# Attention with a ternary feed-forward gate: the feed-forward products in float32, its place in the step loop, and the finish by query tile

## The chip, the cores and the metric

The kernel runs on the 8 cores of one Trainium2 chip. Each core takes two of sixteen batches; the cores share nothing. The metric is the device time in microseconds (us) of the slowest core. Before the change it is 64.76 us (median of 3 runs, 64.69 to 64.84).

## The reference

```python
xn = layernorm(x)                        # x: (16, 256, 128) float32
qkv = xn @ w_qkv.T + b_qkv               # 16 heads of 8 features
q, k = rope(q), rope(k)
scores = q @ k.T / sqrt(8); scores[not causal] = min
attn = exp(scores - max); attn /= sum(attn) + 1e-8
s = (attn @ v) @ w_out.T + b_out
Wq = clip(round(W / (mean(|W|) + 1e-5)), -1, 1)      # for W1 (512 x 128), W2 (128 x 512)
g = silu(relu(xn @ Wq1.T + b1) @ Wq2.T + b2)
return x + s * g
```

## The kernel before, in words

Each core writes out five programs by hand, one for each engine (`@block.sync`, `tensor`, `vector`, `scalar`, `gpsimd`), which meet at semaphores. Within an engine the order is that of the code.

*Preparation.* SyncE loads x in two parts, the projection weights, then (L275) both feed-forward matrices in one transfer, and the late weights. TensorE (L523 on) keeps itself busy with products of a zero tile (`keep_warm`), builds the rotation tables, transposes the normalised tokens of each batch and projects them to queries and keys in float32. The first batch is rotated by VectorE (`turn`, `low`), the second by ScalarE and GpSimd. Rotated values are split in half-precision high and low parts and spread over 32-row groups by `stack` (L331), two products for each piece.

*The loop.* The scores of both batches are 24 units of 512 columns: 4 groups `n` (two batches, two halves of the heads) of 6 units. Unit `u` is computed twice. `first_pass(u)` (L342) gives the scores with a causal mask added, for VectorE's `maximum` (L698). When a group's six maxima are there, VectorE splits them in two half-precision parts (`shift`), TensorE transposes them (`transpose_maxima`, L368) and `place_shift` (L822) copies them into `placed`, in two halves `jp`, both by ScalarE but for the last one. `second_pass(u)` (L388), eight steps (`LAG`) later, computes the scores with the maximum taken off, transposed; ScalarE takes the exponential, GpSimd clears what is masked (`causal`), and `weigh` (L419) multiplies with the values, extended by a column of ones for the sums. Two PSUM banks alternate for either pass, so first pass `u` waits for maximum `u - 2` and second pass `u` for exponential `u - 2`. `for step in range(LAST)` issues first pass `step`, second pass `step - LAG` and what the constants at the top place in a step.

*The feed-forward.* VectorE sums the absolute weights of both matrices (L676), TensorE adds them up (L549), VectorE thresholds them to -1, 0, 1 in half precision. `hidden(f)` (L493, steps 3 to 6) gives 128 hidden features for all 512 tokens: two half-precision products, of the high and the low part of the tokens. `relu` (L847) runs on ScalarE twice for each block, to half precision (L852) and to float32 (L853); GpSimd subtracts them for the low part (`low_h`, L1012). `feed_forward(t)` (L506, steps 16 to 19) gives 128 tokens: eight half-precision products; the bias is added by a half-precision product of three parts that GpSimd makes (`split_biases`). Tanh and the gate product follow at steps 20 and 21.

*The finish.* After the loop eight second passes are left. `heads_to_tokens` transposes the weighted sums, VectorE normalises, `heads_to_features` transposes back, `out_project` (L473) multiplies with `w_out`, `gate` (L764) multiplies with the gate and adds x; SyncE stores a batch at a time. For the second batch these steps follow one another with both query tiles together.

## Time and profile before

| | us |
|---|---|
| median of 3 runs | 64.76 |
| the profiled execution's own time | 64.72 |
| its span on the slowest core (all: 61.8 to 63.0) | 63.0 |
| TensorE, VectorE, ScalarE, GpSimd busy | 51.7, 38.4, 39.2, 36.6 |
| weight loads (beside the products) | 30.0 |

The span runs from the first to the last instruction of one core; the time of the execution contains what lies around it. Busy times overlap, and a matmul record ends when its result is written, so records of one burst overlap too: the time of a burst is read from the starts. PE is TensorE, PEld its weight loads, DVE VectorE, ACT ScalarE, POOL GpSimd.

### The profile page before, as it was taken

Reading aid. Unit: us, or ns where it says so; the run is one execution under the profiler, and the core shown is the slowest. Engines: PE = TensorE matmul, PEld = TensorE weight load, DVE = VectorE, ACT = ScalarE, POOL = GpSimd, SP = SyncE. Lnnn points to the kernel's source line nnn. Section 1 sums busy time; section 2 is a strip of 40 time slices with the busy share of each in tenths; the row PEclk is TensorE's granted clock in tenths of the full one; section 3 lists DMA queues with packets and bytes.
Section 4 is the critical chain, followed back from the end, with each engine's and each line's share of the span. In section 5 each row is a group of like instructions: output and inputs, shape, how many; then the busy total and the mean of one; then the engine's idle time right before and its main releaser. Section 6 shows DMA issues by size and latency. Waiting matters only on the chain.

```text
span 63.0 us, 1224 instructions; the slowest of 8 cores (61.8 to 63.0 us)
## 1 busy us (share of the span) xinstructions
PE 51.7 (82%) x444; PEld 30.0 (48%) x444; DVE 38.4 (61%) x88; ACT 39.2 (62%) x70; POOL 36.6 (58%) x75
## 2 busy tenths in 40 slices
PE   1999997879999984397879999999598597998600
PEld 0322674555574342285435685775463354644300
DVE  3766279697975677064699467457897213474340
ACT  0812768764245999999879673499996867500000
...
PEclk9999999999999999999999999999999999999995
...
DMA packets 2396, 3.13 MB, mean 50 GB/s; under 512 B 317, under 2 KB 1494, under 8 KB 2390
## 3 DMA queue, kind: packets, MB, share of 16 engines
...
q10 hardware_dynamic: 36, 0.03, 0.3%
q14 instruction: 3, 0.02, 0.1%
...
## 4 chain that ended last, share of the span: by engine, by line
PE 48%; ACT 24%; DVE 19%; issue 3%; DVEq 0%; ACTq 0%
PE misc L309 8%; ACT placed L827 6%; PE pv L437 6%; ACT probs L875 5%; PE scores_q L365 5%; ACT hT_hi L852 4%; ACT hT L853 4%; PE scores_q L366 4%; PE scores_k L416 4%; DVE mneg L709 3%; DVE turned_lo L664 2%; PE scores_k L309 2%; PE tail L464 2%; DVE wabs L676 2%; PE scores_q L329 2%
## 5 line engine op out<-in xcount | busy, mean ns | idle before, releaser
L709 DVE TENSOR_REDUCE mneg<-scores_q 128x2 f32<-128x512 f32 (+1 forms) x24 | 16.3, 688 | 9.8 <-PE scores_q L366 9.8
L1024 POOL TENSOR_SCALAR_AFFINE_SELECT probs<-probs 128x256 f32<-128x256 f32 (+1 forms) x24 | 11.8, 503 | 9.5 <-ACT probs L875 9.2
L875 ACT ACTIVATE probs<-scores_k 128x512 f32<-128x512 f32 x22 | 12.6, 600 | 4.3 <-PE scores_k L416 4.0
L416 PE MATMUL scores_k<-placed 128*128 128x256 f16 (+1 forms) x58 | 8.5, 248 | 2.0 <-ACT placed L827 1.9
L309 PE MATMUL misc<-warm 128*128 128x512 bf16 x21 | 8.5, 506 | 1.3 <-DVE warm L622 1.3
L366 PE MATMUL scores_q<-mask_bf,ident_bf 128*128 128x256 bf16 (+1 forms) x24 | 7.5, 312 | 0.0
L827 ACT COPY placed<-misc 32x1024 f16<-32x1024 f16 x7 | 7.0, 1003 | 0.2
L416 PEld LDWEIGHTS scores_k<-placed 128*128 128x128 f16 x58 | 4.5, 98 | 4.6 <-ACT placed L827 2.4
L437 PE MATMUL pv<-probs,vaug 128*32 128x256 f32 (+1 forms) x112 | 6.0, 332 | 0.0
L365 PE MATMUL scores_q<-qk_stack,placed 128*128 128x256 f16 (+1 forms) x40 | 5.7, 246 | 0.0
L1015 POOL TENSOR_TENSOR hT_lo<-hT,hT_hi 128x512 f16<-128x512 f32 x4 | 4.6, 1156 | 0.0
L943 POOL MEMSET placed<- 128x512 f32 x8 | 3.8, 525 | 1.2 <-DVE xn L641 1.2
L309 PEld LDWEIGHTS misc<-warm 128*128 128x128 bf16 x21 | 2.4, 122 | 3.9 <-issue 2.6
L437 PEld LDWEIGHTS pv<-probs,vaug 128*32 128x32 f32 x112 | 2.9, 109 | 2.6 <-issue 0.6
L365 PEld LDWEIGHTS scores_q<-qk_stack,placed 128*128 128x128 f16 x40 | 3.2, 98 | 1.1 <-issue 0.3
L365 PE MATMUL scores_q<-qk_stack 32*128 32x256 f16 (+1 forms) x24 | 3.5, 245 | 0.2 <-ACT qk_stack L844 0.2
L1000 POOL TENSOR_TENSOR turn_a<-qk_biased,tables 128x256 f32<-128x256 f32 x2 | 1.8, 920 | 2.7 <-ACT qk_biased L866 2.7
L366 PEld LDWEIGHTS scores_q<-mask_bf,ident_bf 128*128 128x128 bf16 x24 | 2.3, 97 | 1.7 <-issue 1.3
L866 ACT ACTIVATE qk_biased<-pv,pack 128x256 f32<-128x256 f32 x4 | 1.7, 474 | 2.0 <-PE pv L329 2.0
L464 PE MATMUL tail<-ident,oT 128*128 128x128 f32 x8 | 1.7, 297 | 1.3 <-ACT oT L881 0.6
L1009 POOL TENSOR_TENSOR turned_lo<-turned,turned_hi 128x256 f16<-128x256 f32 x2 | 1.3, 670 | 2.3 <-ACT turned_hi L836 2.3
L309 PE MATMUL scores_k<-warm 128*128 128x512 bf16 x7 | 2.7, 379 | 0.0
...
## 6 DMA issues: line engine op xcount, KB each, us to landing
...
rope_rows<-rope_in ACTq DMA_DIRECT2D x1, 30.0 KB
```

The lines of the kernel that those rows point to most:

```text
L309: nc.tensor.matmul(bank, warm[:, 0:bank.shape[0]], warm[:, :], start=True, stop=True)
L365: nc.tensor.matmul(blocks[:, i, keys], q[:, g, queries], k[:, g, keys], start=i == 0, stop=False)
L366: nc.tensor.matmul(blocks[:, :, queries], ident_bf[:, :], mask_bf[:, :].unsqueeze(1).broadcast_to([P, heads, P]), start=False, stop=True). ...
L416: mm = nc.tensor.matmul(keys_bank(unit)[:, wide * i:wide * (i + 1)], k[:, g, keys], q[:, g, queries], start=True, stop=True)
L437: mm = nc.tensor.matmul(bank[QUAD * g:QUAD * (g + 1), P * tile:S], values_of(T * b + tile, h, jp), p, start=tile == 0 and jp == 0, stop=ti ...
L464: mm = nc.tensor.transpose(tail[:, P * i:P * (i + 1)], oT[:, n, P * i:P * (i + 1)], ident)
L709: nc.vector.tensor_reduce(dst, src, axis=AX_X, op=ALU.max, negate=True).then_inc(max_ready, 1)
L827: nc.scalar.copy(placed[other:other + QUAD, b, jp, m, :, :], misc[own:own + QUAD, :].bitcast(F16)[:, 0:S].unsqueeze(1).broadcast_to([QUAD, ...
L875: nc.scalar.activation(probs[:, n, u // 3, KINDS[u % 3], :], keys_bank(unit), ACT.Exp, scale=SCALE).then_inc(exp_ready, 1)
L943: pool.memset(placed[:, b, jp, m, :, :].rearrange("p g s -> p (g s)").bitcast(F32), 0.0).then_inc(placed_cleared, 1)
L1015: pool.tensor_tensor(hT_lo[:, f, :], hT[:, f, :], hT_hi[:, f, :], ALU.subtract).then_inc(h_lo_ready, 1)
L1024: nc.gpsimd.affine_select(out=view, in_=view, pattern=[[0, heads], [1, P]], compare_op=ALU.is_ge, fill=0.0, base=0, channel_multiplier=-1) ...
```

## The change

The feed-forward takes float32 tokens, hidden values and ternary weights: one float32 product in place of two half-precision ones; `xnT_hi`, `xnT_lo`, `hT_hi`, `hT_lo`, `low_x`, `low_h`, `high_x`, `split_biases` and their waits go, and biases are float32 products with one input row. `hidden` stands at steps 2, 3, 4 and 6 and alternates two banks; block 1's ReLU goes to VectorE, each of the others is one pass of ScalarE. `feed_forward` stands at steps 11 to 14, the gate at 16 and 17. The weight matrices load, are summed (`absolute`) and thresholded one by one. `place_shift(n, 0)` of groups 0 to 2 goes to VectorE. `project(1, (0,))` moves between the two halves of the first batch's stacking. Second passes 13 to 17 come in steps 21 to 23. Units 22 and 23 are masked by a product (`MASKED_BY_PE`) and not by GpSimd. The last unit is added with its probabilities as the weights, after the heads have been turned to tokens, and the second batch's finish runs by query tile, the last tile stored by ScalarE. 28 `keep_warm` products become 17. The diff, cut and without its indentation; the rest is removed names, semaphores and equal edits:

```diff
-PACKS = 3
-WEIGHTS, LATE = 1, 2
-VALUES_STEP = 2
-VALUES_COPY_STEP = 2
-HIDDEN_STEP = 3
-HIGH_STEPS = (3, 4)
+MASKED_BY_PE = 22
+PACKS = 4
+QUANT1, QUANT2, LATE = 1, 2, 3
+SECOND_AT = {**{step: (step - LAG,) for step in range(LAG, 21)}, 21: (13, 14), 22: (15, 16), 23: (17,)}
+VALUES_STEP = 5
+VALUES_COPY_STEP = 5
+HIDDEN_AT = {2: 0, 3: 1, 4: 2, 6: 3}
+HIGH_STEPS = (2, 4)
 STACK_STEP = 9
-BELOW_STEPS = (1, 9)
-QUANTISE_STEPS = (1, 12)
-FORWARD_STEP = 16
-GATE_STEP = 19
-WARM_BESIDE_FIRST = {0: 1, 1: 1, 2: 1, 3: 1, 4: 1, 5: 1}
-WARM_BESIDE_SECOND = {4: 1, 5: 1, 6: 1, 7: 1}
-WARM_UPS = 9
+ABS_STEP = 5
+GAMMA_STEP = 7
+BELOW_STEPS = (None, 9)
+QUANTISE_STEPS = (None, 10)
+FORWARD_STEP = 11
+GATE_STEP = 15
+WARM_BESIDE_FIRST = {0: 1, 2: 1, 3: 1, 8: 1}
+WARM_UPS = 8
...
 sp.dma_start(packs[0][:], pack0_in).then_inc(pack_loaded[0], 16)
+sp.dma_start(packs[QUANT1][:], pack1_in).then_inc(pack_loaded[QUANT1], 16)
 sp.wait_ge(x_loaded[1], 16)
-sp.dma_start(packs[WEIGHTS][:], pack1_in).then_inc(pack_loaded[WEIGHTS], 16)
-sp.dma_start(packs[LATE][:], pack2_in).then_inc(pack_loaded[LATE], 16)
+sp.dma_start(packs[LATE][:], pack3_in).then_inc(pack_loaded[LATE], 16)
+sp.dma_start(packs[QUANT2][:], pack2_in).then_inc(pack_loaded[QUANT2], 16)
 sp.dma_start(bias_rows[:, :], bias_in).then_inc(bias_loaded, 16)
-sp.wait_ge(pack_loaded[WEIGHTS], 16)
...
-    sp.wait_ge(res_ready, b + 1)
-    sp.dma_start(results[b], res[:, b, :].rearrange("p (i d) -> p i d", i=T)).then_inc(stored, 16)
-sp.wait_ge(stored, 16 * NB)
+sp.wait_ge(res_ready, 1)
+sp.dma_start(results[0], res[:, 0, :].rearrange("p (i d) -> p i d", i=T)).then_inc(stored, 16)
+sp.wait_ge(res_ready, 2)
+sp.dma_start(results[1][:, 0, :], res[:, 1, 0:P]).then_inc(stored, 16)
+sp.wait_ge(stored, 32)
...
-            pe.wait_ge(shift_by_act, 2 * n + 1 + u // 3)
+    if u == 0:
+        if n < NG - 1:
+            pe.wait_ge(shift_by_dve, n + 1)
         else:
-            pe.wait_ge(shift_by_dve, 1)
+            pe.wait_ge(shift_by_act, NG)
+    if u == 3:
+        if n < NG - 1:
+            pe.wait_ge(shift_by_act, n + 1)
+        else:
+            pe.wait_ge(shift_by_dve, NG)
...
             pe.wait_ge(exp_ready, unit - 3)
-    keep_warm(WARM_BESIDE_SECOND.get(unit, 0), keys_bank(unit))
     wide = 512 // heads
     keys = slice(0, P) if kind < 2 else slice(P, S)
     queries = slice(S - wide, S)
+    masked = unit >= MASKED_BY_PE
     for i in range(heads):
         g = 2 * kind + i if kind < 2 else i
         mm = nc.tensor.matmul(keys_bank(unit)[:, wide * i:wide * (i + 1)], k[:, g, keys], q[:, g, queries],
-                              start=True, stop=True)
+                              start=i == 0 or not masked, stop=not masked)
+    if masked:
+        mm = nc.tensor.matmul(keys_bank(unit).rearrange("p (h q) -> p h q", h=heads)[:, :, 0:P], mask_bf[:, :],
+                              ident_bf[:, :].unsqueeze(1).broadcast_to([P, heads, P]), start=False, stop=True)
     mm.then_inc(second_ps, 1)
...
+def add_last_sums(u):
+    n, b, unit = NG - 1, NB - 1, NU * (NG - 1) + u
+    if unit < MASKED_BY_PE:
+        pe.wait_ge(causal_ready, unit + 1)
+    else:
+        pe.wait_ge(exp_ready, unit + 1)
+    for i in range(2):
+        mm = nc.tensor.matmul(pv[QUAD * (2 * (u - 3) + i):QUAD * (2 * (u - 3) + i + 1), 1, 0:S],
+                              values_of(T * b, head_of(3, 2 * (u - 3) + i), 1),
+                              probs[:, n, 1, u - 3, S * i:S * (i + 1)], start=False, stop=True)
+    if u == 4:
+        mm.then_inc(pv_ps, 1)
+def last_heads_to_tokens():
+    pe.wait_ge(oT_ready, NG)
+    pe.wait_ge(onorm_ready, NG - 1)
+    for i in range(T):
+        mm = nc.tensor.matmul((tail[:, 0:P], pv[:, 0, 0:P])[i], oT[:, NG - 1, P * i:P * (i + 1)], ident,
+                              start=True, stop=i == 0)
+        if i == 0:
+            mm.then_inc(o_ps, 1)
+def add_last_unit():
+    pe.wait_ge(exp_ready, LAST)
+    for g in range(G):
+        mm = nc.tensor.matmul(pv[:, 0, SLOT * (2 * g + 1):SLOT * (2 * g + 2)],
+                              probs[:, NG - 1, 1, 2, P * g:P * (g + 1)],
+                              vaug[:, NT - 1, 2 * head_of(3, g) + 1, :], start=False, stop=g == G - 1)
+    mm.then_inc(o_ps, 1)
...
 def out_project(b):
-    if b == 0:
-        pe.wait_ge(pack_loaded[LATE], 16)
-    pe.wait_ge(onT_ready, b + 1)
-    nc.tensor.matmul(tail[:, 0:S], ones_bf[:, :], bias_parts[:, 1:2, :].broadcast_to([P, T, D]),
+    pe.wait_ge(exp_ready, LAST - 1)
+    pe.wait_ge(onT_ready, 1)
+    bank = second_bank[:, 0, :]
+    nc.tensor.matmul(bank[:, 0:S], ones[0:1, :], bias_rows[:, D:2 * D].unsqueeze(1).broadcast_to([1, T, D]),
                      start=True, stop=False)
     for i in range(T):
-        mm = nc.tensor.matmul(tail[:, P * i:P * (i + 1)], onT[:, b, P * i:P * (i + 1)], wout,
+        mm = nc.tensor.matmul(bank[:, P * i:P * (i + 1)], onT[:, b, P * i:P * (i + 1)], wout,
                               start=False, stop=i == T - 1)
...
+def open_last_projection():
+    pe.wait_ge(exp_ready, LAST - 2)
+    for i in range(T):
+        nc.tensor.matmul(first_bank[:, i, 0:P], ones[0:1, :], bias_rows[:, D:2 * D], start=True, stop=False)
+def last_to_features(i):
+    pe.wait_ge(onorm_ready, NG + i)
+    nc.tensor.transpose((misc[:, 0:P], pv[:, 1, 0:P])[i], onorm[:, 1, i, :], ident).then_inc(onT_ps, 1)
+def last_projection(i):
+    pe.wait_ge(onT_ready, 2 + i)
+    nc.tensor.matmul(first_bank[:, i, 0:P], onT[:, 1, P * i:P * (i + 1)], wout, start=False, stop=True
+                     ).then_inc(proj_ps, 1)
...
-        pe.wait_ge(xnT_lo_ready, 2)
...
-                              part[:, :, :].rearrange("p b s -> p (b s)"), start=k == 0, stop=k == 1)
-    mm.then_inc(h_ps, 1)
+    if f >= 2:
+        pe.wait_ge(*relu_done(f - 2))
+    nc.tensor.matmul(hidden_bank(f), w1q[:, P * f:P * (f + 1)], xnT[:, :, :].rearrange("p b s -> p (b s)"),
+                     start=True, stop=True).then_inc(h_ps, 1)
 def feed_forward(t):
     if t == 0:
-        pe.wait_ge(h_lo_ready, FB)
...
         pe.wait_ge(weights_ready, 2)
         pe.wait_ge(v_ready, 1)
-        pe.wait_ge(ones_bf_made, 1)
-        pe.wait_ge(bias_ready, 3)
-        nc.tensor.matmul(tail[:, :], ones_bf[:, :], bias_parts[:, 0:1, :].broadcast_to([P, NT, D]),
+        pe.wait_ge(bias_loaded, 16)
+        nc.tensor.matmul(tail[:, :], ones[0:1, :], bias_rows[:, 0:D].unsqueeze(1).broadcast_to([1, NT, D]),
                          start=True, stop=False)
     for f in range(FB):
-        for k, part in enumerate((hT_hi, hT_lo)):
-            mm = nc.tensor.matmul(tail[:, P * t:P * (t + 1)], part[:, f, P * t:P * (t + 1)],
-                                  w2q[:, P * f:P * (f + 1)], start=False, stop=t == NT - 1 and f == FB - 1 and k == 1)
+        mm = nc.tensor.matmul(tail[:, P * t:P * (t + 1)], hT[:, f, P * t:P * (t + 1)],
+                              w2q[:, P * f:P * (f + 1)], start=False, stop=t == NT - 1 and f == FB - 1)
     mm.then_inc(z_ps, 1)
...
+def gamma(n):
+    if n == 0:
+        pe.wait_ge(ones_made, 1)
+    pe.wait_ge(abs_ready, n + 1)
+    if n == 1:
+        pe.wait_ge(biased_by_act, 4)
+    nc.tensor.matmul(gamma_bank(n), ones[:, :], wabs[:, n:n + 1], start=True, stop=True).then_inc(gamma_ps, 1)
...
+spare = pv[:, 1, :]
+keep_warm(WARM_UPS, spare)
...
-keep_warm(1)
+keep_warm(1, spare)
 transpose_x(0)
-keep_warm(2)
+keep_warm(1, spare)
 project(0, (0, 1))
 transpose_x(1)
-project(1, (0,))
 pe.wait_ge(select_made, 4)
 pe.wait_ge(hi_ready, 1)
@@ -539,14 +586,13 @@
 pe.wait_ge(tables_ready, 1)
 stack(0, 0, 0, tail[:, :])
 stack(0, 0, 1, second_bank[:, 0, :])
-keep_warm(1)
+keep_warm(1, spare)
+project(1, (0,))
 pe.wait_ge(hi_ready, 2)
 pe.wait_ge(lo_by_dve, 2)
 stack(0, 1, 0, second_bank[:, 1, :])
...
-    if step == 3:
-        pe.wait_ge(quant_step, 1)
-    keep_warm(WARM_BESIDE_FIRST.get(step, 0), second_bank[:, 0, :] if step < 3 else misc[:, :])
+    for unit in SECOND_AT.get(step, ()):
+        second_pass(unit)
     if step == 1:
         project(1, (1,))
+    elif step < 1:
+        keep_warm(WARM_BESIDE_FIRST.get(step, 0), spare)
+    else:
+        if step == LAG:
+            pe.wait_ge(v_ready, 1)
+        keep_warm(WARM_BESIDE_FIRST.get(step, 0), tail[:, :])
+    if step in HIDDEN_AT:
+        hidden(HIDDEN_AT[step])
     for n in reversed(range(NG)):
         at = step - NU * n
         if at == 6:
+            if n == 0:
+                pe.wait_ge(quant_step, 1)
             transpose_maxima(n)
         if at == 4 and n == NG - 1:
             transpose_last_maxima(0)
-        if at == LAG + 6:
+        if at == LAG + 5:
             weigh(n, 0)
-        if at == LAG + 9:
+        if at == LAG + 8:
             weigh(n, 1)
...
-            heads_to_tokens(n)
     if step == VALUES_STEP:
         values()
...
             if side == 0:
...
+second_pass(18)
+weigh(2, 0)
 transpose_last_maxima(1)
-second_pass(17)
-second_pass(18)
+second_pass(19)
 heads_to_tokens(1)
-second_pass(19)
-weigh(2, 0)
 second_pass(20)
 second_pass(21)
 weigh(2, 1)
 second_pass(22)
+second_pass(23)
+weigh(3, 0)
 heads_to_features(0)
-second_pass(23)
+heads_to_tokens(2)
+add_last_sums(3)
+add_last_sums(4)
+open_last_projection()
 out_project(0)
-weigh(3, 0)
-heads_to_tokens(2)
-weigh_last(3)
-keep_warm(2)
-heads_to_tokens(3)
-keep_warm(2)
-heads_to_features(1)
-keep_warm(1)
-out_project(1)
+last_heads_to_tokens()
+add_last_unit()
+keep_warm(1, second_bank[:, 1, :])
+last_to_features(0)
+keep_warm(1, second_bank[:, 1, :])
+last_to_features(1)
+last_projection(0)
+last_projection(1)
 @block.vector
...
+def relu(f):
+    dve.wait_ge(h_ps, f + 1)
+    dve.tensor_scalar(hT[:, f, :], hidden_bank(f), b1[:, f:f + 1], 0.0, ALU.add, ALU.max).then_inc(h_by_dve, 1)
...
 for step in range(LAST):
     maximum(step)
     if step == 0:
-        thresholds()
+        compare(0)
+        quantise(0)
+    if HIDDEN_AT.get(step) == 1:
+        dve.wait_ge(pack_loaded[LATE], 16)
+        relu(1)
+    if step == GAMMA_STEP:
+        thresholds(1)
     for n in range(NG):
         at = step - NU * n
         if at == 5 and n < NG - 1:
...
-        if at == LAG + 14 and n == 0:
-            normalise_heads(n)
+        if at == 6:
+            place_shift(n, 0)
+    if step == ABS_STEP:
+        absolute(1)
     if step in BELOW_STEPS:
         compare(BELOW_STEPS.index(step))
     if step in QUANTISE_STEPS:
         quantise(QUANTISE_STEPS.index(step))
+    if step == LAST - 2:
+        normalise_heads(0)
     if step == GATE_STEP + 2:
         dve.wait_ge(tanh_ready, 1)
         nc.vector.scalar_tensor_tensor(gate2[:, :], th[:, :], 1.0, tail[:, :], ALU.add, ALU.mult
                                        ).then_inc(gate_ready, 1)
+def normalise_last(i):
+    heads = (tail[:, 0:P], pv[:, 0, 0:P])[i].rearrange("p (n w) -> p n w", w=SLOT)
+    inverse = linv[:, NG - 1, 8 * i:8 * (i + 1)]
+    dve.wait_ge(o_ps, NG + i)
+    nc.vector.reciprocal(inverse, heads[:, :, DK]).then_inc(inverse_ready, 1)
+    dve.wait_ge(inverse_ready, NG + i)
+    dve.tensor_tensor(onorm[:, 1, i, D // 2:D].rearrange("p (h d) -> p h d", d=DK), heads[:, :, 0:DK],
+                      inverse.unsqueeze(2).broadcast_to([P, 8, DK]), ALU.mult).then_inc(onorm_ready, 1)
+def last_gate(i):
+    tokens = slice(P * i, P * (i + 1))
+    dve.wait_ge(proj_ps, 2 + i)
+    nc.vector.scalar_tensor_tensor(sg[:, 1, tokens], first_bank[:, i, 0:P], 0.5,
+                                   gate2[:, S + P * i:S + P * (i + 1)], ALU.mult, ALU.mult).then_inc(sg_ready, 1)
+    dve.wait_ge(sg_ready, 2 + i)
+    dve.tensor_tensor(res[:, 1, tokens], sg[:, 1, tokens], xs[:, T + i, :], ALU.add).then_inc(res_ready, 1)
 shift_last(1)
 place_shift(3, 1)
 normalise_heads(1)
 weighted_copy(2)
-gate(0)
+features_copy(0)
 normalise_heads(2)
 weighted_copy(3)
-normalise_heads(3)
-features_copy(1)
-gate(1)
+normalise_last(0)
+gate(0)
+normalise_last(1)
+last_gate(0)
+last_gate(1)
 @block.scalar
...
-        nc.scalar.copy(xnT[:, 0, :], second_bank[:, 0, 0:S]).then_inc(xnT_ready, 1)
+act.wait_ge(xnT_ps, 1)
+nc.scalar.copy(xnT[:, 0, :], second_bank[:, 0, 0:S]).then_inc(xnT_ready, 1)
+act.wait_ge(rope_ps, 1)
+nc.scalar.copy(tables[:, :], tail[:, :]).then_inc(tables_ready, 1)
 nc.scalar.activation(table_touch[:, 1:2], eps[:, :], ACT.Exp)
...
     act.wait_ge(h_ps, f + 1)
-    nc.scalar.activation(hT_hi[:, f, :], hidden_bank(f), ACT.Relu, bias=b1[:, f:f + 1]).then_inc(h_hi_ready, 1)
-    nc.scalar.activation(hT[:, f, :], hidden_bank(f), ACT.Relu, bias=b1[:, f:f + 1]).then_inc(h_ready, 1)
+    nc.scalar.activation(hT[:, f, :], hidden_bank(f), ACT.Relu, bias=b1[:, f:f + 1]).then_inc(h_by_act, 1)
...
-        exponential(step - LAG)
+    if HIDDEN_AT.get(step) in (0, 2, 3):
+        relu(HIDDEN_AT[step])
+    if step == LAST - 2:
+        place_shift(NG - 1, 0)
+    for unit in SECOND_AT.get(step, ()):
...
         if at == 6:
-            place_shift(n, 0)
             place_shift(n, 1)
-        if at == 4 and n == NG - 1:
-            place_shift(n, 0)
...
+for unit in range(18, LAST):
     exponential(unit)
-features_copy(0)
-exponential(22)
-exponential(23)
+for i in range(T):
+    act.wait_ge(onT_ps, 2 + i)
+    nc.scalar.activation(onT[:, 1, P * i:P * (i + 1)], (misc[:, 0:P], pv[:, 1, 0:P])[i], ACT.Identity, bias=bv
+                         ).then_inc(onT_ready, 1)
+act.wait_ge(res_ready, 3)
+act.dma_start(out.rearrange("b (i p) d -> b p i d", p=P)[1][:, 1, :], res[:, 1, P:S]).then_inc(late_stored, 16)
+act.wait_ge(late_stored, 16)
...
-pool.wait_ge(xn_ready, T)
...
+clear_placed(0)
...
-low_x(0)
-low_x(1)
+pool.wait_ge(lo_by_dve, 2)
...
-for unit in range(LAST):
+for unit in range(MASKED_BY_PE):
     causal(unit)
-    if 1 <= unit < 1 + FB:
-        low_h(unit - 1)
```

## Rows read from the trace of the kernel before

**Rows 1.** The page: span, and two of its parts, busy time and 40 slices.

```profile
span 63.0 us, 1224 instructions; the slowest of 8 cores (61.8 to 63.0 us)
PE 51.7 (82%) x444; PEld 30.0 (48%) x444; DVE 38.4 (61%) x88; ACT 39.2 (62%) x70; POOL 36.6 (58%) x75
PEclk9999999999999999999999999999999999999995
```

**Rows 2.** The chain of waits: start us, us, what ran.

```profile
19.84 0.69 ACT hT_hi L852
25.22 1.00 ACT placed L827
```

**Rows 3.** The timeline: start us, us, engine, line, what [idle before].

```profile
22.78 0.30 PE L375 MATMUL misc<-ident_h,mparts 128*64 128x128 f16 x2 [0.23 <-DVE mparts L718]
26.27 0.39 PE L416 MATMUL scores_k<-placed 128*128 128x256 f16 x2 [1.89 <-ACT placed L827]
```

**Rows 4.** Stages: us; busy PE, PEld, DVE, ACT, POOL; PEclk, DMA.

```profile
24.40:26.30 1.90, 0.03 (x1) 0.03 (x2) 0.87 (x2) 1.85 (x4) 1.77 (x6) 1.00 0.00 0
36.00:42.00 6.00, 6.00 (x85) 4.69 (x83) 3.91 (x7) 3.58 (x6) 3.38 (x7) 1.00 0.01 3
```

**Rows 5.** The timeline, the finish.

```profile
53.34 1.08 ACT L875 ACTIVATE probs<-scores_k 128x512 f32<-128x512 f32 x2
55.38 0.86 PE L450 MATMUL pv<-probs,vaug 128*32 128x256 f32 x16
60.21 0.42 DVE L770 TENSOR_TENSOR res<-sg,xs 128x256 f32<-128x256 f32 x1
```

**Rows 6.** The chain of waits, products of three kinds.

```profile
19.32 0.45 PE scores_k L503 x2
37.12 0.45 PE tail L519 x8
38.22 0.79 PE pv L437 x16
```

**Rows 7.** Groups by form: busy us, mean ns | idle before.

```profile
L329 PE MATMUL scores_q<-xnT,pack 128*128 128x256 f32 x8 | 2.0, 392 | 0.0
L709 DVE TENSOR_REDUCE mneg<-scores_q 128x2 f32<-128x512 f32 x16 | 11.0, 688 | 6.8 <-PE scores_q L366 6.7
L827 ACT COPY placed<-misc 32x1024 f16<-32x1024 f16 x7 | 7.0, 1003 | 0.2
L738 DVE COPY placed<-misc 32x1024 f16<-32x1024 f16 x1 | 0.7, 695 | 0.4 <-PE misc L385 0.4
L691 DVE TENSOR_SCALAR below<-pack,thr 128x512 f32<-128x512 f32 x2 | 1.0, 477 | 0.0
L696 DVE SCALAR_TENSOR_TENSOR w2q<-pack,thr,below 128x512 f16<-128x512 f32 x1 | 1.1, 1121 | 0.0
```

**Rows 8.** The timeline, the first batch's low halves and `values()`.

```profile
10.57 0.42 DVE L664 TENSOR_TENSOR turned_lo<-turned,turned_hi 128x256 f16<-128x256 f32 x1
11.81 0.67 POOL L992 TENSOR_TENSOR xnT_lo<-xnT,xnT_hi 128x256 f16<-128x256 f32 x1
11.86 0.90 DVE L664 TENSOR_TENSOR turned_lo<-turned,turned_hi 128x256 f16<-128x256 f32 x1 [0.54 <-ACT turned_hi L836]
...
17.51 1.05 PE L490 MATMUL tail<-pack,xnT 128*128 128x128 f32 x8
```

**Rows 9.** The timeline, step 18 and the last maxima's copy.

```profile
39.40 0.38 PE L365 MATMUL scores_q<-qk_stack,placed 128*128 128x256 f16 x2
45.77 1.00 ACT L827 COPY placed<-misc 32x1024 f16<-32x1024 f16 x1
```

**Rows 10.** The timeline, the start.

```profile
1.26 4.02 PE L309 MATMUL misc<-warm 128*128 128x512 bf16 x9 [1.26 <-DVE warm L622]
5.53 0.30 DVE L636 BATCH_NORM_AGGREGATE mv<-stats 128x2 f32<-128x6 f32 x2
6.82 0.37 ACT L819 COPY xnT<-scores_k 128x256 f32<-128x256 f32 x1 [0.38 <-PE scores_k L316]
```

188 lines of the change are left out of this document (59 added, 129 removed).

## The prediction

> **What bounds the kernel now.** I read the page first, then the chain of waits, then the stages, and last single instructions. The page has TensorE busy for 51.7 of 63.0 us at a granted clock that only falls in the last slice [rows 1], so a change that adds TensorE work has to be paid somewhere. The chain shows where TensorE does not bound: from 19.84 to 25.22 it runs through ScalarE, which makes each hidden block twice (half precision, then float32: eight passes), and only then copies the first group's transposed maxima into `placed` [rows 2]. Those maxima had left TensorE by 23.08 (22.78 + 0.30) and the first second-pass product starts at 26.27 [rows 3]. In between TensorE works 0.03 of 1.90 us [rows 4]. From there the end is set by 24 units of second pass and exponentials; TensorE is busy 6.00 of 6.00 us while the second feed-forward layer runs [rows 4]; the last exponential ends at 53.34 + 1.08 = 54.42; then a serial finish to 60.63, and 2.37 us of output transfer [rows 5]. The profiled execution took 64.72 us, 1.72 beyond its span; the median of the runs is 64.76. About 0.2% (0.13 us) is what a measurement of this kernel can tell from no change.
>
> **Prices.** Two half-precision hidden products of 512 columns take 0.45 us [rows 6]; eight float32 records of 256 columns (four products) take 2.0 with a tail of about 0.2, so 0.22 each, and one float32 hidden product (two records of 512 columns) costs 0.86 [rows 7]. Four of them add 4 x 0.41 = 1.6 us. A token tile of the second layer takes 0.45 now [rows 6]; eight float32 records of 128 columns take 1.05, less the tail 0.85 [rows 8]: four tiles add 1.6. A float32 bias product with one input row is not in the trace: at least 0.22 per 512 columns (what half precision shows in the chain, 0.45 / 2), at most 0.86; I take 0.85, because the columns are the same. It adds 0.6 in the second layer. A group of sixteen value records costs 0.79, and about 0.1 ahead of it [rows 6].
>
> **Up to the first scores: +0.1.** The title's order, first batch projected ahead of the second's transposes, is already the order before. What moves is the second batch's first projection, from beside DVE's rotation to between the two stackings. TensorE would finish the first stacking at 12.1, a warm-up at 12.3, the projection (four records, 0.88) at 13.2, and start the second stacking there instead of at 12.90 (12.76, the end of the low half, plus 0.14). The low half took 0.90 us beside GpSimd's subtraction at 11.81, against 0.42 for the other [rows 8]; that subtraction is gone, so DVE is ready at 12.3 and TensorE is late by 0.3. VectorE's copy of the last stack comes 0.3 late too; the row sum of one weight matrix instead of two stands ahead of it (0.6 saved, but hidden). The first first-pass product needs only the three copies of ScalarE, 0.3 late like the rest, but had waited 0.2 behind the threshold product before: it comes 0.1 late. If the projection were free it would be -0.2.
> The Trainium skill ("GPSIMD Engine Reference", Specifications) says that GpSimd shares its SBUF interface with VectorE, which contends where VectorE reads two SBUF inputs; 0.90 against 0.42 agrees. By that rule alone this step would be 0.5 us earlier; the projection in front takes it back.
>
> **First pass to the first second pass: -1.8.** I follow the queues. First-pass product u waits for maximum u-2; a maximum is 0.69 [rows 7]. `quantise(0)` ends about 17.3, hidden(0) runs 17.35 to 18.2, hidden(1) 18.75 to 19.6, hidden(2) 19.9 to 20.8, `values()` 21.2 to 22.1, hidden(3) 22.5 to 23.35, each behind one first-pass group (0.33 to 0.44). The ReLU on VectorE isn't in the trace: from 0.48 (the comparison) to 1.12 (a quantisation) [rows 7]; I take 0.69, a PSUM read of 512 columns like the maximum. It and the absolute sum (as many columns again, 0.65) stand in DVE's queue before maxima; the shift of group 0 is ready at 22.55, so the transposes wait for hidden(3) and end at 23.7 (before: 23.08). But then they are not behind five ReLUs: VectorE copies one half by 24.45 (0.69), ScalarE the other by 25.3 (1.00) [rows 7], as it has only relu(3) ahead. The second pass begins at 24.5 instead of 26.27. GpSimd loses the four low halves and the bias splitting, which nobody waited for after it became free; worth nothing itself.
>
> **Steps 9 to 14, the second layer: the gain is spent.** Maxima, comparison, and the second quantisation (0.7 to 1.12) put w2q at 29.0; stacking of batch 1 is through at 28.2. Then bias and tile 0 take 1.7 (to 30.75), and tiles 1 to 3 0.85 each behind their step: first pass 0.33 to 0.44, second 0.22, one value group 0.9. TensorE is the bound and reaches step 15 at 36.6. Six warm-ups less beside the loop give back 6 x 0.22 = 1.3 on the way. Steps 15 to 17 take 0.55 each and one value group 0.9, so step 18 begins at 39.3. Before it began at 39.40 [rows 9], with two tiles, 0.9, still to do; now none is left.
>
> **Steps 16 to 23: neutral, then dense.** The gate product now comes at step 17, in front of maximum 18, and three copies of maxima of 0.69 are on VectorE. Its queue then reads: maximum 17 at 39.3, shift, gate, maximum 18 done 41.75, copy done 42.4, maxima 19 and 20 done 43.7, 21 at 44.8. Units 12 to 14 follow, the last maxima are transposed at 45.6 and ScalarE copies them 45.8 to 46.8, where it stood before (45.77) [rows 9]. The gain is in what comes after: nine exponentials of 0.54 to 0.60 (1.08 / 2, [rows 5]) with one copy of 0.5 among them, and only 0.5 us of waits, because units 16 and 17 are already computed and 22 and 23 need no GpSimd mask: 53.2 instead of 54.42, -1.2. The masks on TensorE cost 0.11 and 0.21.
>
> **The finish: +0.6.** TensorE's queue from 52.4: weigh 0.8, transposes 0.25 and 0.25, two sums 0.45 each, opening 0.45, the first batch's projection with its float32 bias 0.9, the last heads as a product 0.45, `add_last_unit` with eight records. The last is not in the trace: between 0.45 (eight half-precision records) and 1.05 (eight float32 ones) [rows 6, 8]; I take 0.95, as the weights loaded are 128 columns of float32. It ends at 57.5. All this except the sum of unit 23 stands in front of it in one queue, so the last exponential, at 53.2, is followed by 4.3 us of TensorE. After it the per-tile finish is short: normalise 0.5, transpose 0.3, bias copy 0.35, projection 0.4, gate and add 0.6, with 0.2 for hand-overs: 60.0. Before, the stretch from the end of the last sums (55.38 + 0.86 = 56.24) to 60.63 took 4.4 [rows 5]; now 2.5. Net: the end of the results moves by -1.2 + 0.6 = -0.6. The last store is half as long and issued by ScalarE, behind nothing there; I take -0.1, with 0.3 either way.
> Sum: 63.0 - 0.6 - 0.1 = 62.3, and 64.72 - 0.7 = 64.0 us.
>
> **Rivals.** (a) The gaps swallow the float32 work: the 1.8 us of the earlier start and a little of the lighter ScalarE and GpSimd (0.2) reach the end. For it: ScalarE's eight ReLU passes become three, GpSimd's subtractions go, and TensorE idles 1.9 us in one stretch alone [rows 4]. Against: TensorE is full in 36 to 42. 64.7 - 2.0 = 62.7.
> (b) TensorE's queue binds from step 2 on. Place: the float32 hidden products stand before first passes 3 to 7, the second layer before first passes 12 to 15. Price: all of 1.6 + 1.6 + 0.6, plus 0.9 of float32 biases at the end, 4.7 against 1.8 gained, 1.3 of warm-ups dropped and 1.0 of shorter finish: +0.6, 65.3. It decides once the first second pass starts later than 25.5. Against it: the wait for ScalarE of 1.9 us covers the first 1.6.
> (c) The warm-up. Nine products of 512 columns at the start take 4.02 us, 0.43 apart, the 1.2 GHz level, while later ones are 0.22 apart (2.4 GHz) [rows 10]. One is dropped there and one before the projection. If the fast level came after the first batch's projection, its side 0 would take 1.8 instead of 0.9, and all behind it 0.9 to 1.1 later: 65.0. Against: the rope product and a warm-up still stand between.
> The Trainium skill ("TensorE: Matmul & The Clock Gate", Part 1) says that the point of the rise depends on a free-running stretch that does not reset at the kernel's start; by it the price would fall in some executions only.
> (d) ScalarE now waits for the second batch's variance (5.83 done, [rows 10]) before it copies the first batch's transpose at 6.82 [rows 10]; slack 0.7 us. The 256 KB of w1 now travel beside that batch's x. If x lands over 0.7 late, all shifts by up to 0.5: 64.5.
> (e) The finish eats everything: K=1 products and the last unit cost their upper bound and add 0.7: 64.7.
>
> **Numbers.** Forecast 64.0, own range 63.4 to 64.5: 0.36. (a) 0.24, (b) 0.18, (c) 0.08, (d) 0.06, (e) 0.08. Faster than by 0.2%: 0.32 of the forecast, all of (a), half of (d), 0.02 of (e): 0.61. Slower: (b), 0.07 of (c), 0.01 each of the forecast and (d), 0.02 of (e): 0.29. The same: 0.10. The range from 62.6 to 65.3 leaves out about a fifth, beyond (a) and (b).
>
> **What would show it.** In the changed profile: first second-pass product at 24.5 (over 25.5: (b)); step 15 of the first pass at 36 to 37 with TensorE full from 29 to 36; ScalarE's last copy of maxima near 45.8 and the last exponential at 53.2; then TensorE unbroken for over 4 us, and 2.5 us from the last unit's sum to the last add. A first batch projection of over 2.5 us would show (c). The prediction is wrong if the steps 16 to 22 are paced by something other than VectorE's queue, or if a float32 product of 512 columns is far from 0.86.

## The result: slower, and the profile after

The changed kernel takes 68.56 us (median of 4 executions, 68.4 to 69.04), against 64.8 for the kernel before on the same chip: a ratio of 1.0545, 95% interval 1.044 to 1.065. Forecast were 64.0, and 62.6 to 65.3 as the range. The sign is wrong and the time is 4.6 us off. (Times below are medians; the ratios leave out executions that lie over 1.5% above the fastest of their kernel or in which one die is behind at a lower clock.)

The page of the changed kernel, beside [rows 1]:

```profile
span 66.9 us, 1209 instructions; the slowest of 8 cores (65.0 to 66.9 us)
PE 56.2 (84%) x444; PEld 34.7 (52%) x444; DVE 42.7 (64%) x99; ACT 33.2 (50%) x61; POOL 26.5 (40%) x59
PEclk9999757999999999999999999999999999999995
PE 55%; DVE 24%; DMA 8%; ACT 5%; issue 3%; SPq 1%
```

ScalarE and GpSimd are relieved as the diff says (39.2 and 36.6 us before), TensorE does 4.5 us more, and two things are new: VectorE holds a quarter of the chain (last row), and the granted clock has a hole near the start. It isn't on every core; the two slowest cores stand 1.0 us and more behind the rest:

```profile
core 0: 65.8 us, clock 1.000
core 2: 65.0 us, clock 0.987
core 3: 66.9 us, clock 0.963
core 5: 66.8 us, clock 0.988
```

The chain of core 3, read from the top, is where the kernel loses:

```profile
1.80 5.30 DMA pack<-pack_in
...
7.24 3.63 PE scores_q L326 x8
...
17.80 1.11 DVE w1q L753
...
24.50 2.32 DVE mparts L773
...
28.24 0.68 DVE placed L795
...
33.37 1.05 PE tail L555 x2
34.42 1.09 PE tail L558 x8
```

First the projection weights land 5.3 us after their issue (3.8 to 4.9 before, by core) and the first batch's projection takes 3.6 where six cores take 2.0; then a quantisation of 1.1; then one instruction of VectorE on 128 x 16 values, the first scaling of the maxima, holds the chain for 2.3. What stands beside it is in the timeline of the same core:

```profile
16.90 0.86 DVE L747 TENSOR_SCALAR below<-pack,thr 128x512 f32<-128x512 f32 x1
20.67 1.02 PE L544 MATMUL scores_k<-xnT,w1q 128*128 128x512 f32 x2
21.80 0.75 DVE L743 TENSOR_SCALAR hT<-scores_k,pack 128x512 f32<-128x512 f32 x1 [0.45 <-PE scores_k L544]
24.25 0.67 POOL L1067 TENSOR_TENSOR turned_lo<-turned,turned_hi 128x256 f16<-128x256 f32 x1 [2.27 <-ACT turned_hi L929]
24.50 2.31 DVE L773 TENSOR_SCALAR mparts<-mneg 128x16 f16<-128x16 f32 x1
24.86 1.92 POOL L1027 MEMSET placed<- 128x512 f32 x4
28.98 0.39 PE L418 MATMUL scores_k<-placed 128*128 128x256 f16 x2
31.07 0.48 DVE L747 TENSOR_SCALAR below<-pack,thr 128x512 f32<-128x512 f32 x1
33.92 0.17 DVE L773 TENSOR_SCALAR mparts<-mneg 128x16 f16<-128x16 f32 x1
56.96 1.09 ACT L963 ACTIVATE probs<-scores_k 128x512 f32<-128x512 f32 x2 [0.50 <-PE scores_k L421]
61.30 0.96 PE L475 MATMUL pv<-vaug,probs 128*128 128x16 f32 x8
64.60 0.29 DVE L887 TENSOR_TENSOR res<-sg,xs 128x128 f32<-128x128 f32 x1
```

The same scaling takes 0.17 for the next group (33.92), while GpSimd is quiet. The long one starts 0.25 after GpSimd's last `turned_lo`, behind which the four clearings of `placed` follow without a break, and it ends at 26.81, with the last of them (24.86 + 1.92 = 26.78). All eight cores show 2.31.

What has moved is seen on a core whose projection starts as before and takes 2.0. Core 0 is one: 7.22 in the change, 7.24 before. Its rows before the change, then after it:

```profile
22.34 0.17 DVE L716 TENSOR_SCALAR mparts<-mneg 128x16 f16<-128x16 f32 x1
23.01 0.67 POOL L1009 TENSOR_TENSOR turned_lo<-turned,turned_hi 128x256 f16<-128x256 f32 x1 [0.79 <-ACT turned_hi L836]
23.62 1.92 POOL L943 MEMSET placed<- 128x512 f32 x4
```
```profile
23.08 0.67 POOL L1067 TENSOR_TENSOR turned_lo<-turned,turned_hi 128x256 f16<-128x256 f32 x1 [2.27 <-ACT turned_hi L929]
23.33 2.31 DVE L773 TENSOR_SCALAR mparts<-mneg 128x16 f16<-128x16 f32 x1
23.69 1.92 POOL L1027 MEMSET placed<- 128x512 f32 x4
27.81 0.39 PE L418 MATMUL scores_k<-placed 128*128 128x256 f16 x2
```

GpSimd's run stands where it stood: its last low half starts at 23.08 (23.01 before), the clearings at 23.69 (23.62 before). The low half waits for ScalarE's `turned_hi` in both kernels, so a lighter GpSimd doesn't bring it forward. The scaling has moved, from 22.34 to 23.33: from 0.67 ahead of that low half to 0.25 behind its start. Counted from the start of the projection it is so on every core that projects in 2.0: the scaling comes after 15.1 us before and 16.1 now, the low half after 15.7 to 15.8 and 15.9.

The projection is slow on two cores, and in two ways. Core 5:

```profile
6.15 0.63 PE L306 MATMUL pv<-warm 128*128 128x512 bf16 x1
7.05 3.70 PE L326 MATMUL scores_q<-xnT,pack 128*128 128x256 f32 x8 [0.28 <-DMA pack<-pack_in]
```

Its warm-up ahead of the projection still takes 0.63, against 0.38 on the cores that are fast by then: the clock rises only after the projection. On core 3 that warm-up takes 0.38, but the profile has the granted clock at 0.55 from 7.2 to 11: it has risen and fallen again, after 2.7 us in which TensorE was busy for 1.25. The late landing alone doesn't do it: on core 0 the weights land as late, TensorE was busy for 1.64 of the same 2.7 us, and the projection takes 2.0.

### The profile page after: what moved, and what is told of

Read it like the earlier page. It is cut to its first block, busy times and chain, and to the rows that moved or that the text cites. A ratio compares the mean times of both kernels' runs of the same rounds, so it can differ in the third digit from the quotient of the medians.

```text
span 66.9 us, 1209 instructions; the slowest of 8 cores (65.0 to 66.9 us)
## 1 busy us (share of the span) xinstructions
PE 56.2 (84%) x444; PEld 34.7 (52%) x444; DVE 42.7 (64%) x99; ACT 33.2 (50%) x61; POOL 26.5 (40%) x59
## 4 chain that ended last, share of the span: by engine, by line
PE 55%; DVE 24%; DMA 8%; ACT 5%; issue 3%; SPq 1%
DMA pack<-pack_in 8%; DVE mneg L766 7%; PE tail L558 6%; PE scores_k L418 6%; PE pv L442 6%; PE scores_q L362 6%; PE scores_q L326 5%; PE scores_k L544 4%; PE scores_q L363 4%; DVE mparts L773 4%; ACT probs L963 3%; DVE placed L795 2%; DVE w1q L753 2%; PE tail L555 2%; ACT placed L923 1%
## 5 line engine op out<-in xcount | busy, mean ns | idle before, releaser
L1077 POOL TENSOR_SCALAR_AFFINE_SELECT probs<-probs 128x256 f32<-128x256 f32 (+1 forms) x22 | 11.1, 506 | 19.2 <-ACT probs L963 18.8
L306 PE MATMUL pv<-warm 128*128 128x512 bf16 x12 | 4.7, 513 | 1.3 <-DVE warm L678 1.3
L923 ACT COPY placed<-misc 32x1024 f16<-32x1024 f16 x4 | 4.0, 1004 | 1.7 <-PE misc L372 0.9
L558 PE MATMUL tail<-w2q,hT 128*128 128x128 f32 x32 | 4.5, 285 | 0.0
L326 PE MATMUL scores_q<-xnT,pack 128*128 128x256 f32 x8 | 3.6, 630 | 1.1 <-DMA pack<-pack_in 1.1
L558 PEld LDWEIGHTS tail<-w2q,hT 128*128 128x128 f32 x32 | 3.9, 191 | 1.1 <-issue 1.0
L544 PE MATMUL scores_k<-xnT,w1q 128*128 128x512 f32 x8 | 4.2, 606 | 0.2 <-DVE w1q L753 0.2
L941 ACT ACTIVATE hT<-scores_k,pack 128x512 f32<-128x512 f32 x3 | 2.1, 687 | 4.0 <-PE scores_k L544 4.0
L326 PEld LDWEIGHTS scores_q<-xnT,pack 128*128 128x128 f32 x8 | 2.4, 305 | 2.0 <-ACT xnT L913 1.4
L773 DVE TENSOR_SCALAR mparts<-mneg 128x16 f16<-128x16 f32 (+1 forms) x5 | 3.2, 641 | 0.2
```

The costliest lines, as they stand in the source:

```text
L306: nc.tensor.matmul(bank, warm[:, 0:bank.shape[0]], warm[:, :], start=True, stop=True)
L326: mm = nc.tensor.matmul(qk_bank(b, side)[:, S * swapped:S * (swapped + 1)], wqk[:, 2 * side + swapped, :], xnT[:, b, :], start=True, stop= ...
L544: nc.tensor.matmul(hidden_bank(f), w1q[:, P * f:P * (f + 1)], xnT[:, :, :].rearrange("p b s -> p (b s)"), start=True, stop=True).then_inc( ...
L558: mm = nc.tensor.matmul(tail[:, P * t:P * (t + 1)], hT[:, f, P * t:P * (t + 1)], w2q[:, P * f:P * (f + 1)], start=False, stop=t == NT - 1 ...
L773: dve.tensor_scalar(coarse, neg, 1.0 / SHIFT_UNITS[0], None, ALU.mult).then_inc(shift_step, 1)
L1077: nc.gpsimd.affine_select(out=view, in_=view, pattern=[[0, heads], [1, P]], compare_op=ALU.is_ge, fill=0.0, base=0, channel_multiplier=-1) ...
```

## The experiments

**Is it the clearing?** Theory A: VectorE's scaling is held by GpSimd's instructions beside it. Theory B: the lower clock at the start, with w1's transfer or the missing warm-ups as its cause, makes the loss.

E1 moves the clearing of the second batch's `placed`:

```diff
             clear_vaug()
             pool.wait_ge(lo_by_dve, 2)
+            clear_placed(1)
             turn(0)
...
             low(1)
-            clear_placed(1)
```

> The changed kernel with GpSimd's four clearings of the second batch's placed tile moved from behind its rotation (where they run beside VectorE's first shift) to ahead of it, where GpSimd waits for ScalarE anyway. Theory A: VectorE's 128x16 scaling of the maxima took 2.31 us instead of 0.17 because it can't start its fast copy mode while GpSimd writes the same memory; then the row falls to 0.17 to 0.4, the first second-pass product comes 2.0 to 2.2 us earlier, and the time falls by 1.8 to 2.2, to 66.4 to 66.8. Rival B (the 2.3 us are a wait for something else, or TensorE's queue binds behind it anyway): the row stays long, or it falls and the time moves by less than 0.7.

Measured: 66.56 (65.87 to 66.63), a ratio to the kernel before of 1.022 (1.014 to 1.029): 2.0 less than the change. Slowest core, timeline:

```profile
24.03 0.67 POOL L1067 TENSOR_TENSOR turned_lo<-turned,turned_hi 128x256 f16<-128x256 f32 x1 [2.27 <-ACT turned_hi L929]
24.28 0.45 DVE L773 TENSOR_SCALAR mparts<-mneg 128x16 f16<-128x16 f32 x1
26.91 0.39 PE L418 MATMUL scores_k<-placed 128*128 128x256 f16 x2
```

The scaling now ends at 24.73, with `turned_lo` (24.70). So it isn't the clearing as such: with the low half alone beside it, VectorE is let in when that ends. The first second pass starts at 25.2 to 25.8 on seven cores (27.0 to 27.8 in the change). The eighth is this slowest one, core 2, and what it has more is the projection (3.75 instead of 2.0, behind a warm-up of 0.63):

```profile
core 1: 63.8 us, clock 0.994
core 2: 64.9 us, clock 1.000
```

E4 leaves the clearing in its place and lets GpSimd wait for each one before the next:

```diff
                         pool.memset(placed[:, b, jp, m, :, :].rearrange("p g s -> p (g s)").bitcast(F32), 0.0
                                     ).then_inc(placed_cleared, 1)
+                        pool.wait_ge(placed_cleared, 4 * b + 2 * jp + m + 1)
```

> The changed kernel with a wait of GpSimd on its own semaphore behind each of the clearings of the placed tile, which stay where they are. What is asked: does VectorE's first scaling of the maxima (2.31 us) wait for the end of the whole run of clearings, or only for the one in progress? If one clearing in progress holds it, the row is 0.3 to 0.9 us long; if the end of the run is needed whatever lies between them, 1.4 to 2.4.

Measured: 65.89 in its one execution, with no core at a lower clock in the projection, so its size is not a comparison of medians. The row decides:

```profile
22.88 0.67 POOL L1068 TENSOR_TENSOR turned_lo<-turned,turned_hi 128x256 f16<-128x256 f32 x1 [2.27 <-ACT turned_hi L929]
23.13 0.91 DVE L773 TENSOR_SCALAR mparts<-mneg 128x16 f16<-128x16 f32 x1
23.48 2.27 POOL L1027 MEMSET placed<- 128x512 f32 x4
```

The scaling comes in at the first gap, behind one clearing (24.04), with the same clearings beside it; all eight cores show 0.91 or 0.92. An engine that merely shared bandwidth would have been slowed all the way. The Trainium skill ("SBUF — State Buffer", Who interferes with whom) calls the port pair that the two engines share an exclusive lock: whoever issues first has it, and a VectorE scaling in a two-port mode waits. The traces agree that the scaling is kept out and not slowed, but 2.31 goes beyond one instruction: it lasts to the end of the run, where 0.91 and 0.45 last to the first pause. An unbroken run doesn't always hold it to its end, though. In E3's profile below, where nothing is changed on GpSimd, four cores show 1.37; core 2:

```profile
23.38 1.37 DVE L773 TENSOR_SCALAR mparts<-mneg 128x16 f16<-128x16 f32 x1
23.73 1.94 POOL L1027 MEMSET placed<- 128x512 f32 x4
```

There VectorE gets in behind the second clearing, and the third takes 0.55 instead of 0.52. In the four profiles with the run unbroken (the change, E2, E3, E5) 27 of 32 cores show 2.31 (one of them 2.30) and five 1.37; what decides is open.

**The clock at the start.** E2 sends w1 behind the second batch's x:

```diff
+            sp.wait_ge(x_loaded[1], 16)
             sp.dma_start(packs[QUANT1][:], pack1_in).then_inc(pack_loaded[QUANT1], 16)
-            sp.wait_ge(x_loaded[1], 16)
```

> The changed kernel with the transfer of the first weight matrix started only when the second batch's x has landed, as before the change. Theory A: that transfer shares the queues with the projection weights, whose landing (5.3 us after issue, 3.9 before) holds the first projection to 7.2 on the slowest core and lets TensorE idle for 1.1 us, after which its clock is at the lower level and the projection takes 3.6 us and not 2.0. Then the projection starts at 6.4 to 6.8 on every core, takes 2.0, and the time falls by 1.0 to 1.6, to 67.0 to 67.5. Rival B (the clock falls for want of warm-ups, whatever the transfer does): one or two cores still show 3.6, and the time falls by under 0.6.

Measured: 68.32 (67.17 to 69.43). In the profiled execution (67.17) every core projects in 1.97 to 1.99 from 6.54 to 6.78 on, the weights land 3.6 to 4.8 after their issue, and the spans are 65.2 to 65.5. In the other three one to four cores end at 66.5 to 67.7. Only one execution is in the profile, so whether those cores lost their time at the start isn't shown, and E2 alone can't say whether the transfer plays a part. The profiles of other runs say more: a late landing is not needed (core 2 of E1 starts its projection at 6.92 and takes 3.75) and not enough (cores 0 and 7 of the change start at 7.22 and 7.14 and take 2.0).

E3 lengthens the warm-ups, 10 at the start and 3 ahead of the projection:

```diff
-WARM_UPS = 8
+WARM_UPS = 10
...
-            keep_warm(1, spare)
+            keep_warm(3, spare)
             project(0, (0, 1))
```

> The changed kernel with ten warm-up products ahead of the rotation tables instead of eight and three instead of one between the transposes and the projection; the transfers are left as they are. Theory A (the transfer is the first cause, the idle time before the projection the second): the projection still starts at 7.0 to 7.3 on the cores where the weights land late, but takes 2.0 us on all; the time falls by 1.0 to 1.4, to 67.2 to 67.6. Rival B (warm-ups don't matter): no change, 68.3 to 68.8.

Measured: 68.24 (67.47 to 69.14), ratio 1.040 (1.031 to 1.050). The ratio is that of three executions (67.47 to 67.89), 0.5 to 1.2 below the change's. Every core of the profile projects in 1.97 to 1.99, but the slowest, core 4, has its hole later. The page's clock row:

```profile
PEclk9999999999999999855999999999999999999995
```

and two stretches of it (us; busy PE, PEld, DVE, ACT, POOL; PEclk, DMA):

```profile
24.00:27.00 3.00, 1.63 (x9) 0.65 (x7) 2.97 (x4) 1.46 (x3) 1.72 (x4) 1.00 0.02 5
27.00:32.00 5.00, 4.69 (x27) 2.96 (x28) 3.49 (x9) 2.56 (x5) 0.82 (x2) 0.66 0.01 3
```

TensorE works 1.63 of 3.00 us while the scaling is held, and from 28 on the clock stands at the lower level. Whether the stall brings the fall is not shown: it is one core's record, and the other three cores with 2.31 in this profile keep the faster level. E6 puts E1 and E3 together (both diffs as above).

> Both repairs in one kernel: the second batch's clearings ahead of its rotation, and ten and three warm-ups. Theory A (the two are separate causes and add up): 68.6 - 2.0 - 0.8 to 1.2, so 65.4 to 65.9; the first second-pass product at 25.3 to 25.9 on every core, no stretch at the lower clock level. Rival B (the lower clock comes in some cores whatever stands ahead): one core still 1.3 to 1.6 longer than the others, 66.4 to 66.8.

Measured: 66.1 (65.62 to 72.58), ratio 1.016 (1.008 to 1.025). In four of five executions the slowest core ends at 63.9 to 64.6, with none standing out; in the fifth (72.58) two cores ran at 0.82 and 0.84 of the clock and ended at up to 70.8. In the profile all eight project at the faster level. Against E1, where one core was late by 1.1 us, that gives back only 0.5: the projection starts at 6.74 to 7.90 here (6.39 to 7.24 in the change), since the first ten warm-ups, the tenth of which still takes 0.63 on four cores, and the three others stand in its way.

**What float32 in the second layer costs.** E5 takes the hidden values and w2 in half precision and leaves their low parts out:

```diff
-        w2q = sb("w2q", [P, F])
-        hT = sb("hT", [P, FB, TOK])
+        w2q = sb("w2q", [P, F], F16)
+        hT = sb("hT", [P, FB, TOK], F16)
```

> The changed kernel with hidden values and second weight matrix rounded to half precision, so that each product of the second feed-forward layer is one half-precision pass and not a float32 one; the low parts are left out of the result. Token tiles fall from 0.9 to 1.1 us to about 0.25. Theory A (TensorE's queue binds in steps 11 to 14, as the prediction had it): 2.5 us less work on the path there; step 15 comes 2.5 to 3 earlier, and the time falls by 2 to 3, to 65.6 to 66.6. Rival B (the exponentials and VectorE's maxima pace those steps, and TensorE's work is beside them): less than 1 us.

Measured: 65.45 (65.45 to 66.3), ratio 1.014 (1.002 to 1.025), 3.1 less than the change; its slowest core (63.7) has the slow projection too, 3.78, so the two compare like with like. The timeline has the unchanged bias product and then a token tile:

```profile
33.05 1.12 PE L555 MATMUL tail<-bias_rows,ones 1*128 1x512 f32 x2
34.10 0.40 PE L558 MATMUL tail<-w2q,hT 128*128 128x128 f16 x4
```

Four half-precision products stand for what takes 1.09 in the chain of the change. Four tiles less 0.7 to 0.8 each are 2.8 to 3.2: this stretch is paid in full, nothing hides it. E7 therefore brings back the two halves for the second layer alone, on top of E6. ScalarE casts each hidden block, GpSimd subtracts, and the second matrix is half precision again:

```diff
-                    mm = nc.tensor.matmul(tail[:, P * t:P * (t + 1)], hT[:, f, P * t:P * (t + 1)],
...
+                    for k, part in enumerate((hT_hi, hT_lo)):
+                        mm = nc.tensor.matmul(tail[:, P * t:P * (t + 1)], part[:, f, P * t:P * (t + 1)],
...
+                nc.scalar.copy(hT_hi[:, f, :], hT[:, f, :]).then_inc(h_hi_ready, 1)
...
+                pool.tensor_tensor(hT_lo[:, f, :], hT[:, f, :], hT_hi[:, f, :], ALU.subtract).then_inc(h_lo_ready, 1)
...
+            for f in range(FB):
+                low_h(f)
```

> As the kernel with both repairs, but the second feed-forward layer from half-precision high and low parts, as before the change: ScalarE casts each hidden block from its float32 copy, GpSimd subtracts, the hidden layer itself and all else stay in float32. A token tile then costs 0.45 and not 0.9 to 1.1. Theory A (TensorE's queue binds in steps 11 to 14): 1.6 to 2.2 faster than with the repairs alone, 63.3 to 64.2, and so faster than before by 0.6 to 1.4. Rival B (ScalarE's four casts and GpSimd's subtractions, 1.2 us each, delay the first second pass or the quantised weights as much as TensorE gains): 65.0 to 65.8.

Measured: 64.26 (64.17 to 64.3), ratio 0.989 (0.982 to 0.996), 1.84 less than E6 and below the kernel before. The scaling takes 0.17 again: ScalarE's casts put GpSimd's last low half 0.4 behind it. The rows show the price of the way. A comparison of VectorE beside GpSimd's subtractions takes 1.43 (0.48 when GpSimd is quiet), and behind it the second matrix is quantised by 30.76. The bias product needs it and starts at 30.86, after a wait of 0.08 in the chain: nearly all of the 0.95 passes while TensorE is busy anyway.

```profile
23.64 0.17 DVE L777 TENSOR_SCALAR mparts<-mneg 128x16 f16<-128x16 f32 x1
24.72 4.50 POOL L1080 TENSOR_TENSOR hT_lo<-hT,hT_hi 128x512 f16<-128x512 f32 x4
28.07 1.43 DVE L751 TENSOR_SCALAR below<-pack,thr 128x512 f32<-128x512 f32 x1
30.02 0.74 DVE L757 SCALAR_TENSOR_TENSOR w2q<-pack,thr,below 128x512 f16<-128x512 f32 x1
30.86 1.09 PE L558 MATMUL tail<-bias_rows,ones 1*128 1x512 f32 x2
```

**The finish.** E8 is E7 with `out_project(0)` moved from ahead of the last heads to between the two `last_to_features`, where a warm-up stood, and VectorE's `gate(0)` behind `normalise_last(1)`.

> As the kernel with halves, and the first batch's projection with its bias, 1.1 us of TensorE, moved behind the last unit's sum, into TensorE's waits for the per-tile finish; VectorE's gate for the first batch goes behind both normalisations. Theory A (TensorE's queue between the last exponential and the last unit's sum sets the end): the last unit's sum comes 1.1 earlier, of which 0.5 to 0.6 is given back since projection and gate then stand in the finish: 0.4 to 0.7 faster than with halves alone. Rival B: the gate now delays the last tiles by all of its 0.85: within 0.2 of it.

Measured: 64.87 (63.9 to 64.95), ratio 0.992 (0.982 to 1.002). One execution of ten gave 63.9; in the other nine, cores at a lower clock ended at about 63.1. E9 adds one warm-up where `out_project(0)` had stood.

> The kernel of e8_halves_defer with one warm-up product of 512 columns put where the output projection of the first batch stood before, so that TensorE's count of products in the finish is that of e7_halves. If TensorE's lower granted clock at the end of e8 came from the work taken out of the idle gap in the finish, the granted clock is 9 in the last slices again on most cores and the time is that of e8's one undisturbed execution, 63.9 (63.7 to 64.1). If the lower clock has nothing to do with that gap (the state of the die), it is still there and the time is about 64.8. If the warm-up itself delays the transposes of the last heads, up to 0.4 is added to either.

Measured: 64.91 (64.08 to 64.96), ratio 0.998 (0.994 to 1.002), with two of twelve executions at 64.1 to 64.2: the faster time is not restored. The clock rows of the slowest cores, E7 first, then E8, whose row E9's repeats:

```profile
PEclk9999999999999999999999999999999999999996
```
```profile
PEclk9999999999999999999999999999999999998555
```

Fewer cores have the hole in E9's profile (one, against five in E8's), but one is enough. The reason that had been given, work taken out of a gap, finds no support: one product of 512 columns in its place didn't restore the time. More of it was not tried, and what lowers the clock there stays open. The shorter order itself is worth about 0.4 where the clock holds, by one execution (63.9 against 64.26).

**Warm-ups against their place.** E10 is E7 with the warm-ups of the change (8 and 1).

> The kernel of e7_halves with the warm-ups of the changed kernel (8, and 1 ahead of the first projection, in place of 10 and 3). If the three warm-ups ahead of the projection are what keeps its clock up, some cores again project in 3.6 rather than 2.0 and the median is 0.8 to 1.6 above e7_halves (65.0 to 65.9). If they only push the projection later, the time is up to 0.7 below e7_halves (63.6 to 64.2). Where both hold, executions differ: about 63.7 in some and about 65.3 in others.

Measured: 64.1 (63.56 to 67.99); 63.56, 63.59 and 63.65 in three executions, and in the other three one core or two were late (64.56, 64.7, 67.99). The ratio to the kernel before, of the first three, is 0.979 (0.972 to 0.986). The third guess, executions of two kinds, is what came. In the profile, one of the good ones, the spans are 61.3 to 61.8 and the second pass starts at 24.89 to 25.45 on all cores. The slowest:

```profile
23.06 0.17 DVE L777 TENSOR_SCALAR mparts<-mneg 128x16 f16<-128x16 f32 x1
25.45 0.38 PE L422 MATMUL scores_k<-placed 128*128 128x256 f16 x2
```

So the warm-ups cost about 0.6 (64.26 against 63.6) and spare a loss of 1 us and more in some executions. By medians the two are alike. E7 is faster than the kernel before in all its four executions, E10 in the six only by its median and its three good ones.

## Why the prediction was wrong, step by step

**The step that failed: first pass to the first second pass.** The prediction had the shift ready at 22.55, put its cost at next to nothing, and let the second pass begin at 24.5. Two things went wrong there, the second because of the first.

*The time of the shift.* On core 0, which starts its projection as before, the shift starts at 23.33, 0.8 after the forecast and 1.0 after the 22.34 of the kernel before. The queues ahead of it are slower than forecast at each step: the first quantisation ends at 17.73 (17.3 forecast), `hidden(1)` to `hidden(3)` start at 19.50, 20.89 and 23.62 (18.75, 19.9 and 22.5). Part of it is the comparison in front of that quantisation, 0.87 beside GpSimd's rotation where 0.48 was the price [rows 7]; that GpSimd holds this one too is likely and was not tested. Core 2's shift at 22.52 looks like a hit on 22.55 only because that core projects 0.8 earlier: luck.

*The wait.* Before the change the shift ran 0.67 ahead of GpSimd's last low half, and at 22.55 it would still have been 0.5 ahead. At 23.33 it stands 0.25 behind the start of a run that hasn't moved, and 0.17 us become 2.31. The prediction had no term for this. It cited [rows 8] for a VectorE instruction stretched by GpSimd, 0.90 against 0.42, and applied it to the instructions that stood there, not to those that the change would bring together. Its sentence that GpSimd's lost work is "worth nothing itself" holds: that work stood behind the clearings or long before them. What it left out is what GpSimd still does at the new time of the shift. No rival had it either. Price: 2.0 by E1. No run moves the shift alone, but E7 and E10 bear out the order: there the low half comes 0.4 behind the shift (the clearings are out of the way as in E1, which had 0.45), and the scaling takes 0.17 on all sixteen cores.

Without the long stall the second pass starts at 25.2 to 25.8 in E1, still 0.7 to 1.3 after the forecast 24.5. The price of 0.86 for a hidden product stood for its columns; in the records each is 1.02 to 1.12 from start to result, and `hidden(3)` ended 0.8 later than forecast (24.20 against 23.35 on E1's core 0) with the transposes behind it. On VectorE the copy of the maxima then waits 0.3 more behind a sum and a maximum. This is rival (b)'s place, TensorE's queue from step 2 on, and by these rows it came true for the hidden layer.

**Rival (c), the clock at the start, came true on the slowest core.** It had a chance of 0.08, and its mechanism is what core 5 of the change and core 2 of E1 show: the faster level comes after the first batch's projection, which takes 3.7 instead of 2.0. The price, 1.1 in E1's profile (64.9 against 63.8), is the one given. The chance was too low. Before, two warm-ups stand ahead of the projection on every core, and both together take 0.75 or less even on the core where the level rises last; in the change one is left, and on some cores it still takes 0.63. One core in eight decides the time, so what comes on some cores in some executions comes in most executions: the slowest core of the change ends at 66.7 to 67.3 in all four, that of E1 at 64.8 or 64.9 in three of four. With ten and three warm-ups no core of three profiles (E3, E6, E7) projects at the lower level. The Trainium skill ("TensorE: Matmul & The Clock Gate", Part 1) has the point of the rise vary from run to run; core by core the traces agree. The early fall on core 3 is a second mechanism that the prediction did not have; why it fell is open beyond this, that TensorE had been idle for more than half of the 2.7 us ahead of it. Rival (d) did not come: x lands as before, in 2.3 to 3.1 us on all cores; what lands late beside w1 are the projection weights.

**The sum.** Off by 4.6, and by the rows of core 3 it adds up. The shift is 0.8 late by the queues (core 0), and 1.2 more by the projection at the lower clock (24.50 against 23.33). The scaling is 2.1 too long (2.31 for 0.17). From its end to the second pass it takes 2.2 and not 1.8, which adds 0.4. Behind the second pass 0.1 is left. So 4.5 of the 4.6 lie ahead of the first second pass (28.98 against 24.5).

**What held.** From the first second pass to the end of the span the change takes 66.9 - 28.98 = 37.9 us, E1's core 0 63.4 - 25.5 = 37.9, and forecast were 62.3 - 24.5 = 37.8. That the figures agree so well is in part luck, as two errors cancel. TensorE is full through the second layer (8.70 of 8.70 us from 33.3 to 42.0), tiles cost 0.89 to 1.09 in the chain (0.85 forecast) and the bias 1.05 (0.85), 1.0 more in all; step 15 comes 13.0 behind the second pass (12.1 forecast). By the end of the last exponential 0.4 of that is left (29.1 against 28.7), and the output transfer gives back 0.3. The finish, from the last exponential's end (58.05) to the last result (64.89), takes 6.84 us against 6.21 before [rows 5], the +0.6 forecast, with `add_last_unit` at 0.96 (0.95 forecast). So rival (b)'s mechanism was in the sum for the second layer, and E5 shows that stretch paid in full. Its threshold, a second pass later than 25.5, was crossed by the shift; without the long stall E1's seven cores lie on both sides of it (25.24 to 25.79). What the prediction did not weigh is the alternative: with halves in the second layer alone, the gain of the early start isn't spent there (E7, E10).
